# A wait of GpSimd for VectorE's last routing table, ahead of the weights' low parts from the tenth chunk on

## The edit

GpSimd waits for the semaphore `t_back`, which VectorE raises with the last routing table (`back`, line 915 of the kernel before), after the last scatter and ahead of the low parts of chunks 9, 10 and 11. Nothing else is changed; GpSimd's later work follows in the same order.

```diff
             for group in range(1, len(GROUPS)):
                 scatter(group)
+
+            pool.wait_ge(t_back, 1)
             for h in range(9, EARLY_CH):
                 low_part(h)
```

## The program it belongs to

```python
x = x + xattn(layernorm(x), token_ids, ctx)
xf = layernorm(x).reshape(1024, 256)
probs = softmax(xf @ gate_w)                     # 8 experts
w, idx = top_k(probs, 2);  w = w / w.sum(-1)
out = silu_mul(xf @ base_gate_up) @ base_down    # shared expert
for e in range(8):
    out += comb[:, e] * (silu_mul(xf @ expert_gate_up[e]) @ expert_down[e])
return x + out
```

## The kernel as it stood

| what | before |
|---|---|
| median of three runs | 257.74 us |
| the profiled execution's own time | 257.98 us |
| its span in the trace | 256.2 us |
| TensorE matmuls busy | 197.5 us (77%) |
| VectorE busy | 127.2 us (50%) |
| ScalarE busy | 95.8 us (37%) |
| GpSimd busy | 164.4 us (64%) |
| TensorE's share of the chain that ended last | 59% |
| low parts of weights on GpSimd | 27 of 2383 ns |
| high parts of weights on GpSimd | 15 of 2408 ns |

### Profiler output for the unedited kernel

The page is one execution under the profiler, slowest core; times in us unless marked ns, Lnnn a source line. Parts: engine busy times, 40 slices in busy tenths (PEclk is TensorE's granted clock), DMA queues, the critical chain, the costliest instruction groups (busy, mean ns, idle before and its releaser), DMA issues.

```text
span 256.2 us, 4581 instructions
## 1 busy us (share of the span) xinstructions
PE 197.5 (77%) x1191; PEld 173.4 (68%) x1192; DVE 127.2 (50%) x308; ACT 95.8 (37%) x182; POOL 164.4 (64%) x133
## 2 busy tenths in 40 slices
PE   0220799986971992668999999999999999999810
PEld 0220578875761881657888888889889889889710
DVE  2840666966780499784342342333333333338830
ACT  2060486555632162132434334434433433433200
POOL 3682607628447479899999899999990001777570
PEclk9999999976795698599999999999999999999985
DMA  6935963332212244662334434434111111554130
GB/s 170 373 137 151 320 227 93 117 122 85 81 40 83 83 146 145 191 244 104 138 123 143 143 123 139 142 128 133 56 56 48 55 61 42 142 146 123 65 107 12
DMA packets 20602, 32.29 MB, mean 126 GB/s; under 512 B 2672, under 2 KB 16112, under 8 KB 20592
## 3 DMA queue, kind: packets, MB, share of 16 engines
q1 hardware_dynamic: 15312, 17.46, 20.8%
q0 software_dynamic: 4464, 14.17, 16.4%
q10 hardware_dynamic: 816, 0.53, 0.9%
HBM read 22.84 MB, written 9.32 MB: 125 GB/s over the span
## 4 chain that ended last, share of the span: by engine, by line
PE 59%; DVE 17%; POOL 8%; DMA 5%; issue 4%; ACT 3%; SPq 1%; DVEq 0%
PE ps_up L985 31%; PE ps_dn L985 19%; PE ps_at L976 5%; DVE tab_row L899 3%; PE ps_xT L976 3%; POOL rows_in L388 2%; POOL by_ctx L361 2%; DMA xres<-by_ctx 2%; POOL w_lo L376 2%; DMA xa<-in_x_dram 2%; DVE less L749 2%; DVE aT_lo L622 1%; DVE xres L935 1%; DVE share L925 1%; PE ps_x L976 1%
## 5 line engine op out<-in xcount | busy, mean ns | idle before, releaser
L376 POOL TENSOR_TENSOR w_lo<-raw,w_hi 128x1024 fp32r<-128x1024 f32 x27 | 64.2, 2383 | 17.1 <-ACT w_hi L469 15.9
L622 DVE TENSOR_TENSOR aT_lo<-ps_at,aT_hi 128x512 fp32r<-128x512 f32 (+1 forms) x37 | 25.1, 679 | 39.2 <-ACT aT_hi L469 39.2
L985 PE MATMUL ps_up<-w_lo,xT_hi 128*128 (+2 forms) x126 | 40.8, 406 | 1.2 <-ACT xT_hi L469 0.8
L985 PE MATMUL ps_up<-w_hi,xT_lo 128*128 (+2 forms) x126 | 37.7, 381 | 3.1 <-DVE xT_lo L622 3.0
L836 DVE TENSOR_TENSOR hid<-hid,ps_up 128x512 f32<-128x512 f32 x31 | 21.3, 687 | 36.8 <-PE ps_up L985 36.7
L985 PE MATMUL ps_up<-w_hi,xT_hi 128*128 (+2 forms) x126 | 37.5, 380 | 0.0
L432 POOL TENSOR_TENSOR w_hi<-raw,zeros 128x1024 fp32r<-128x1024 f32 x15 | 36.1, 2408 | 2.2 <-DMA raw<-_ffn_expert_gate_up_dram 1.3
L985 PE MATMUL ps_dn<-w_hi,aT_lo 128*128 (+1 forms) x146 | 26.7, 301 | 10.9 <-DVE aT_lo L622 10.9
L447 POOL DMA_INDIRECT raw<-rows_done,back x16 | 15.4, 965 | 29.3 <-DMA rows_done<-io 24.7
L469 ACT ACTIVATE aT_hi<-ps_at 128x512 fp32r<-128x512 f32 (+1 forms) x37 | 21.9, 591 | 23.6 <-PE ps_at L976 23.5
L985 PEld LDWEIGHTS ps_dn<-w_hi,aT_lo 128*128 128x128 f32 x146 | 21.8, 202 | 12.6 <-DVE aT_lo L622 12.6
(11 more groups left out here) (173 smaller groups left out, 277.1 us busy)
## 6 DMA issues: line engine op xcount, KB each, us to landing
raw<-_ffn_expert_gate_up_dram POOLq DMA_DIRECT2D x10, 512.0 KB, 3.7
raw<-_ffn_expert_gate_up_dram SPq DMA_DIRECT2D x6, 512.0 KB, 3.7
io<-rows_in SPq DMA_DIRECT2D x23, 128.0 KB, 2.0
rows_done<-io SPq DMA_DIRECT2D x23, 128.0 KB
raw<-n_L_ffn_expert_down_dram POOLq DMA_DIRECT2D x5, 512.0 KB, 3.9
raw<-n_L_ffn_expert_down_dram SPq DMA_DIRECT2D x3, 512.0 KB, 3.4
rows_in<-zeros SPq DMA_DIRECT2D x9, 128.0 KB, 10.8
xres<-by_ctx SPq DMA_DIRECT2D x2, 518.0 KB, 4.3
```

The costliest lines, as they stand in the source:

```text
L376: g.tensor_tensor(w_lo[:, w:w + CH], raw[:, (h % RAW) * CH:(h % RAW + 1) * CH], w_hi[:, w:w + CH], ALU.subtract).then_inc(w_los, 1)
L622: v.tensor_tensor(out, src, hi, ALU.subtract).then_inc(done, 1)
L985: last = m(dst, lhs(k)[a], rhs(k)[b], start=(n == 0 and k == 0), stop=(n == len(parts) - 1 and k == ks - 1))
```

## Forecast, written ahead of the run

It took TensorE to be bound by a stalled VectorE where the change acts. Of 7.8 us earlier entry, 3.4 us would be kept at the eighth expert, less some tenths for a lowered clock: 255.0 us, range 252.4 to 259.8.

## Measured

Run time went up by 1.7%.

The changed kernel takes 262.01 us, the median of four runs (260.98 to 262.37), against 257.72 us of four runs of the kernel before (257.09 to 262.6). The ratio is 1.0168 with a 95% interval of 1.0127 to 1.021: slower by 1.3 to 2.1%. Of 36 executions of the kernel before, here and beside the experiments, 16 took 257.09 to 259.28 us and 20 took 260.74 to 263.21 us, while all eight of the changed kernel took 260.98 to 263.66 us, and every ratio leaves out those over 1.5% above the lowest beside them, so the ratio is to be read, and not the bare medians.

A forecast was written before the change was run, and what follows sets the result against it.

The forecast's parts named there:

- VectorE's 7.5 us table is held off by GpSimd and gets short: At the routing tables, tab_row is held until GpSimd's three low parts end; moving them cuts it from 7.52 to about 0.2 us.
- The last table is ready at 100.0, and GpSimd's stream ends 3.2 us later, at 195.0: GpSimd's low parts start near 100.0 instead of at 96.87, so its last low part ends at 195.0 instead of 191.8.
- A second hold of about 3 us stays at share: The moved low parts meet VectorE's short operations, so a hold of about 3 us stays, as share's 2.69 us before.
- TensorE enters the routed tiles 7.8 us earlier: At the routed tiles' start, TensorE would be 7.8 us earlier, but could not keep all of it.
- The prediction's own two terms: Ahead of the routed tiles, TensorE saves its 7.29 us wait and about 1 us of matmuls at a lowered clock.
- The eighth expert begins at tile 17: At the routed tiles, this expert's start moves from 198.4 to 195.0, limited by its weights, a gain of 3.4 us.
- Some tenths for a lowered clock after the new wait: At the eighth expert, TensorE's wait for weights lowers its clock, taking some tenths of a us off the 3.4 us gain.
- The other split: Eighth expert has three tiles from tile 16; weights come 1.4 us later than TensorE needed them before; about 259.3 us, slower.

## Looking back

### Why the prediction was wrong

It forecast 255.0 us, faster by about 1%, with a range of 252.4 to 259.8. The kernel took 262.01 us against 257.72 before.

**The main cause.** GpSimd makes the weight parts of the routed experts in one long stream, and it ended just before TensorE needed its end: at 191.78 us, for the eighth expert's first tile at 193.58. The new wait starts the stream's low parts at 100.04 instead of 96.87, so it ends at 194.90. TensorE, which the change had put 5.8 us ahead by the second routed tile, waits 4.47 us for it and starts that expert at 195.25, 1.7 us later than before. Its clock falls to the lower level in the wait, and the first product takes 5.07 us in place of 2.76, 2.3 us more. 1.7 + 2.3 = 4.0 us of the 4.3 by which the span grew. The proof is in the opposite case: with the same change, and GpSimd's stream shortened by leaving out most of five high parts, the stream ended at 186.43, TensorE reached the eighth expert at 187.83 without a wait for weights, and the kernel took 253.31 us, a ratio of 0.9761 to the kernel before, while the same cut in the kernel before brought no gain (ratio 1.0072).

Point by point:

- *VectorE's 7.5 us table is held off by GpSimd and gets short.* Right: 7.52 to 0.17 us. The Trainium skill, "SBUF — State Buffer", section "Who interferes with whom", says that VectorE and GpSimd share a port pair that one instruction locks in full, and that a tensor_scalar, or an operation with two operands in SBUF, can be caught by it while a reduction isn't. The traces agree on which operations are held: the tensor_scalar was, through three GpSimd instructions in a row, and with the wait put on an earlier table two such tensor_tensors took 2.46 and 1.87 us, with a tensor_reduce of 0.29 us between them.
- *The last table is ready at 100.0, and GpSimd's stream ends 3.2 us later, at 195.0.* Right: released at 100.04, ended at 194.90.
- *A second hold of about 3 us stays at share, and TensorE enters the routed tiles 7.8 us earlier.* The hold didn't occur: share took 0.17 us, since the run of low parts was over. TensorE waited 3.54 us for the rows of its first routed tile instead, behind SyncE's zeroing of the padding, and left that wait at a lowered clock; the lead was 5.8 us at the second tile. (The prediction's own two terms, 7.29 and about 1 us, would add up to 8.3.) This error cost nothing in the end, as the lead was lost at the eighth expert whatever its size.
- *The eighth expert begins at tile 17, so its start moves from 198.4 to 195.0, a gain of 3.4 us.* This is the first step that failed. It begins at tile 16, as the wait at 195.25 shows. The number of tiles in use, 19, was read from the trace; how they are split among the experts was not, and tile 17 was taken for the forecast without a row that shows it. The other split was named as the way to the slower side, with weights 1.4 us late and 259.3 us; late they were by 1.7.
- *Some tenths for a lowered clock after the new wait.* The second step that failed, by its size: it was 2.3 us. Without this even the right tile gives 259.3 us, inside the range; with it the sum is 261.6, beside the measured 262.01. The rows to size it were there: after the 7.29 us wait of the kernel before, the granted clock was 0.50 from 105 to 107. When TensorE was given matmuls to do in place of the wait, the product behind it took 2.73 us. The Trainium skill, "TensorE: Matmul & The Clock Gate", Part 1, says that the throttled clock is the default and that activity releases it; the 5.07 against 2.73 us agree.

How much of the loss the lateness makes alone is less sure. A hold of GpSimd of about the same length in the kernel before, with VectorE's stall left in, cost 1.9 us by the ratio (0.6 to 3.1) and not 4.3. In its trace, though, a wait of 1.85 us for the weights was enough for a first product of 4.58 us, and counted from the start of tab_row it lost 3.6 us, against 4.1 with the change. And the relief was worth having where it came cheap: with GpSimd's wait on an earlier table, raised as GpSimd came to it, the kernel took 256.94 us, a ratio of 0.9891 (0.9805 to 0.9978). What stays open is how much of the 2.3 us a single execution loses, as the clock fell in different places from one to the next. The kernel before can lose as much in its own waits: with only the five high parts cut from it, an execution of 262.67 us waited 4.03 us at the first routed tile in place of 2.98, ran behind that at a granted clock of 0.50, and was 5.0 us later at the second tile. The 4.3 us are what the change costs against an execution in which this did not happen.

### What to carry to other kernels

Before an engine is made to wait, find the last consumer of its stream and the slack there: 1.8 us of slack, 90 us after the change, decided this case, and a delay of 3.1 us in a stream that hardly idles was never made up. An engine relieved upstream comes early to the next limit, and TensorE can pay for the wait there twice, in the wait and in the clock after it. Where a hold is to be moved off a critical table, wait for the first table that frees the path and not for the last one.

### What the runs showed of the hardware

A TensorE wait of 1.85 us was followed by a lowered clock too: the product behind it started at full speed and slowed 1 us later, taking 4.58 us, while in the kernel before a wait of 3.0 us at the first routed tile was followed by matmuls at the usual pace (ten in 2.54 us). In the changed kernel TensorE waited 3.54 us for the rows of its first routed tile, and the granted clock was 0.50 from 105 to 110; with GpSimd's wait on an earlier table it waited 3.53 us at the same place, and the clock was 1.00 there. The length of the wait alone did not tell which.

A held VectorE operation did not always get in at the end of the GpSimd instruction that held it. The tensor_scalar for tab_row was held for 7.52 us, through three GpSimd operations in a row (6.94 us). Two tensor_tensors beside such a run of three (7.10 us, or 2.37 each) took 2.46 and 1.87 us, one GpSimd operation each. Another tensor_scalar, for den in the kernel before with five high parts cut, took 1.82 us and ended with the GpSimd operation beside it, so the kind of operation alone does not decide. What does was not tested.
